# Small heads' attention outputs: values as stationary 32-column tiles on four strips, turned back before the division

## What was changed

In the products the values become the stationary operand: a tile of 32 columns that begins at the head's values (the columns behind the head's own belong to its neighbours), written to the strip of 32 partitions that belongs to the head; the turned probabilities are the moving operand, 128 columns. Up to four units of a sequence fill one bank (`w`). ScalarE copies the bank to SBUF, TensorE turns it back 128x128 block by block into the bank `o`, and VectorE divides from there, one step later than before. In the stream of the last group the calls of `keep_busy` in the attention (bf16 products that nothing reads) are taken out. MAIN_ORDER and SIDE_AT are written anew.

```diff
+            def head_products(st, tag, u, turned_probs):
+                per, d1 = SMALL[tag]
+                b, q = u // per, u % per
+                for h in range(4):
+                    at = ((b * per + q) * 4 + h) * d1
+                    last = mm(bank(st, (tag, "w", b))[32 * h:32 * h + 32, q * T:q * T + T], value_row[tag][:, at:at + 32],
+                              turned_probs[:, h * T:h * T + T], start=True, stop=True)
+                return last
+
+            def heads_back(i, st, tag, b):
+                wait_emptied(pe, i, st, (tag, "w", b))
+                for q in range(SMALL[tag][0]):
+                    last = nc.tensor.transpose(bank(st, (tag, "o", b))[:, q * T:q * T + T], outs_at[st][:, q, :], ident[:, :])
+                last.then_inc(filled[st], 1)
...
-                        for h in range(4):
-                            at = (q * 4 + h) * d1
-                            last = mm(bank(SIDE, (tag, "o", b))[:, at:at + d1], s_probsT[:, n, h * 128:h * 128 + 128],
-                                      value[:, b, q * 4 + h, :], start=True, stop=True)
+                        last = head_products(SIDE, tag, u, s_probsT[:, n, :])
...
+                    if j and 2 * j % per == 0:
+                        heads_back(i, SIDE, tag, 2 * j // per - 1)
                     yield
                 outputs(PAIRS[tag] - 1)
+                yield
+                heads_back(i, SIDE, tag, G - 1)
                 yield
...
                 for j in range(PAIRS[tag]):
-                    keep_busy(4, 4)
                     turns(j)
+                    if j >= 2 and 2 * (j - 1) % per == 0:
+                        heads_back(i, LAST, tag, 2 * (j - 1) // per - 1)
                     yield
-                    keep_busy(0, 4)
                     if j:
                         outputs(j - 1)
...
+                    if j and 2 * j % per == 0:
+                        take(i, SIDE, (tag, "w", 2 * j // per - 1), outs_at[SIDE][:, 0:per, :], ACT.Copy, width=per * T,
+                             view=lambda s: s.rearrange("p (q n) -> p q n", n=T))
                     yield
...
-                    o = bank(SIDE, (tag, "o", b))[:, 0:heads * d1].rearrange("p (h d) -> p h d", d=d1)
+                    o = bank(SIDE, (tag, "o", b))[:, 0:heads * 32].rearrange("p (h d) -> p h d", d=32)
...
-SIDE_AT = (5, 5, 6, 9, 11, 14, 17, 17, 21, 23, 32, 33, 35, 36, 40, 44, 47, 47, 52, 52, 55, 58, 61, 63, 65, 67,
...
+SIDE_AT = (0, 3, 4, 5, 8, 8, 10, 10, 12, 15, 16, 19, 21, 24, 26, 29, 33, 40, 42, 48, 49, 53, 56, 59, 62, 65,
...
-MAIN_ORDER = ("i0 i1 aq0 ak0 aq1 mk av10 as0 av00 ak1 av11 ax0 ak2 ax1 av01 as1 av02 aq2 av03 ax2 at0 ax3 at1 "
...
+MAIN_ORDER = ("i0 av00 aq0 mk ak0 aq1 as0 ak1 av10 aq2 av01 as1 av11 av02 ax0 ak2 i1 ax1 aq3 ax2 at0 at1 as2 "
...
```

More of the change, by code:

```diff
@@ L48 @@
 UNITS = C0 * G // 2
-MAIN_ORDER = ("i0 i1 aq0 ak0 aq1 mk av10 as0 av00 ak1 av11 ax0 ak2 ax1 av01 as1 av02 aq2 av03 ax2 at0 ax3 at1 "
[5 rows of a table removed]
-              "ct10 ct11 cs7 co5 cx13 cx14 cx15 ct12 ct13 ct14 co6 ct15 co7 y2 r2 n2 f0 f1 f2 f3 y3 r3 n3").split()
+MAIN_ORDER = ("i0 av00 aq0 mk ak0 aq1 as0 ak1 av10 aq2 av01 as1 av11 av02 ax0 ak2 i1 ax1 aq3 ax2 at0 at1 as2 "
[5 rows of a table added]
+              "co4 cx13 ct11 cs7 co5 cx14 cx15 ct12 ct13 ct14 co6 ct15 co7 y2 r2 n2 f0 f1 f2 f3 y3 r3 n3").split()
 def main_items(name):
@@ L152, in attention @@
             if j and j % per == 0:
-                order.append(((tag, "o", j // per - 1), 7, "D"))
+                order.append(((tag, "w", j // per - 1), 7, "A"))
             if j < PAIRS[tag]:
                 order.extend(((tag, "t", 2 * j + n), 5 + n, "AD"[n]) for n in range(2))
+            if j and j % per == 0:
+                order.append(((tag, "o", j // per - 1), 7, "D"))
     order += [(("l1", "q"), 5, "D"), (("l1", "k"), 6, "A"), (("l1", "v"), 7, "D")]
@@ L206, in attention @@
             order.extend(((tag, "t", 2 * j + n), (5, 6, 0, 1)[2 * (j % 2) + n], "AD"[n]) for n in range(2))
+            if j >= 2 and (j - 1) % per == 0:
+                order.append(((tag, "o", (j - 1) // per - 1), 7, "D"))
             scalar.extend([(tag, "s", 2 * j + 2)] if j + 1 < pairs else [])
@@ L210, in attention @@
             if j and j % per == 0:
-                order.append(((tag, "o", j // per - 1), 7, "D"))
+                order.append(((tag, "w", j // per - 1), 7, "A"))
+                scalar.append((tag, "w", j // per - 1))
             if j + 2 < pairs:
                 scores(j + 2)
+        if (pairs - 1) % per == 0:
+            order.append(((tag, "o", G - 2), 7, "D"))
+        order.append(((tag, "w", G - 1), 7, "A"))
+        scalar.append((tag, "w", G - 1))
         order.append(((tag, "o", G - 1), 7, "D"))
@@ L397, in build_program @@
         kx = sb("kx", [128, 4, GT])
-        l1v = sb("l1v", [128, G, H1, D1 + 1])
+        l1v_row = sb("l1v", [128, G * H1 * (D1 + 1) + 32])
+        l1v = l1v_row[:, 0:G * H1 * (D1 + 1)].rearrange("p (g h d) -> p g h d", g=G, h=H1)
         l2v = sb("l2v", [128, G, 129])
-        l3v = sb("l3v", [128, G, H3, D3 + 1])
+        l3v_row = sb("l3v", [128, G * H3 * (D3 + 1) + 32])
+        l3v = l3v_row[:, 0:G * H3 * (D3 + 1)].rearrange("p (g h d) -> p g h d", g=G, h=H3)
+        value_row = {"l1": l1v_row, "l3": l3v_row}
         x1T = sb("x1T", [128, GT])
@@ L441, in build_program @@
         l3b_last = queries[:, 1, :]
+        outs_at = {SIDE: l2v[:, :, 0:T], LAST: probsT[:, 2, :].rearrange("p (q n) -> p q n", q=G)}
         x2_all = sb("x2_all", [128, T, B])
@@ L614, in _ @@
             link(P.memset(minus_half[:, :], -0.5))
+            link(P.memset(l1v_row[:, G * H1 * (D1 + 1):], 0.0))
+            link(P.memset(l3v_row[:, G * H3 * (D3 + 1):], 0.0))
             link(P.memset(l1v[:, :, :, D1:D1 + 1], 1.0))
@@ L666, in side @@
                     yield
-                for _ in range(3 * PAIRS["l1"] + 1):
+                for _ in range(3 * PAIRS["l1"] + 2):
                     yield
@@ L700, in side @@
                 yield
-                for _ in range(3 * PAIRS["l3"] + 1):
+                for _ in range(3 * PAIRS["l3"] + 2):
                     yield
@@ L721, in last @@
                 yield
-                for _ in range(2 * PAIRS["l1"] + 2):
+                for _ in range(2 * PAIRS["l1"] + 3):
                     yield
@@ L751, in last @@
                 yield
-                for _ in range(2 * PAIRS["l3"] + 2):
+                for _ in range(2 * PAIRS["l3"] + 3):
                     yield
@@ L928, in main, with attention_small @@
                     yield
-            def attention_small(i, tag, value):
+            def head_products(st, tag, u, turned_probs):
[11 more added lines that the diff above has]
+                last.then_inc(filled[st], 1)
+            def attention_small(i, tag):
                 per, d1 = SMALL[tag]
@@ L997, in side @@
                 wait_emptied(pe, i, SIDE, ("l1", "v"))
-                yield from attention_small(i, "l1", l1v)
+                yield from attention_small(i, "l1")
                 for blk, q_src, kv_src in (("en", c2T, c2T), ("d0", x1T, x1T), ("d1", x_side, encT)):
@@ L1069, in side @@
                 wait_emptied(pe, i, SIDE, ("l3", "q"))
-                yield from attention_small(i, "l3", l3v)
+                yield from attention_small(i, "l3")
                 turn4(SIDE, ("l3", "ot"), lambda b: token(tok, b))
@@ L1116, in hold, with attention_last @@
                         wait_emptied(pe, i, st, st.before[name])
-            def attention_last(i, tag, value, spread_keys):
+            def attention_last(i, tag, spread_keys):
                 per, d1 = SMALL[tag]
@@ L1145, in outputs @@
                         if q == 0:
[L1146 to L1151, removed]
+                            hold(i, LAST, (tag, "w", b))
+                        last = head_products(LAST, tag, u, last_probsT[j % 2][:, n, :])
                     if q == per - 1:
@@ L1167, in attention_last @@
                     yield
+                if 2 * (PAIRS[tag] - 1) % per == 0:
+                    heads_back(i, LAST, tag, G - 2)
                 outputs(PAIRS[tag] - 1)
+                yield
+                heads_back(i, LAST, tag, G - 1)
                 yield
@@ L1205, in last @@
                 wait_emptied(pe, i, LAST, ("l1", "v"))
-                yield from attention_last(i, "l1", l1v, kx)
+                yield from attention_last(i, "l1", kx)
                 one(LAST, ("d0", "q"), square("d0", "q"), x1T[:, :])
@@ L1289, in last @@
                 wait_emptied(pe, i, AHEAD, ("l3", "v"))
-                yield from attention_last(i, "l3", l3v, kx_l3)
+                yield from attention_last(i, "l3", kx_l3)
                 turn4(LAST, ("l3", "ot"), lambda b: token(tok, b))
@@ L1474, in attention_small @@
             def attention_small(i, tag, before):
+                per = SMALL[tag][0]
                 for j in range(PAIRS[tag]):
@@ L1481, in attention_small @@
```

(18 more changed lines are left out.)

## The program it belongs to

```python
def _L1_xattn_ref(queries, keys, values, attention_mask, Wq, bq, Wk, bk, Wv, bv):
    ...
    qh, kh, vh = (_split_heads(q), _split_heads(k), _split_heads(v))
    score = jnp.einsum('bhqd,bhkd->bhqk', qh, kh) / jnp.sqrt(jnp.float32(HD))
    row_mask = (attention_mask == 0)[:, None, :, None]
    score = jnp.where(row_mask, jnp.float32(-1000000000.0), score)
    attn = jax.nn.softmax(score, axis=-1)
    a = jnp.einsum('bhqk,bhkd->bhqd', attn, vh)
    ...
def _L3_xattn_ref(...):
    def _mha(q_in, kv_in, W_qkv, b_qkv, W_o, b_o):
        ...
        scores = jnp.einsum('bhqd,bhkd->bhqk', q, k) * (1.0 / np.sqrt(HD))
        attn = jax.nn.softmax(scores, axis=-1)
        out = jnp.einsum('bhqk,bhkd->bhqd', attn, v)
        ...
x = _L0_xattn_ref(x, ctx_1024, ...)   # 16 heads of 64, two attentions and a feed-forward
x = _L1_xattn_ref(x, ctx_1024, ...)
x = _L2_xattn_ref(x, ctx_1024, ...)   # linear attention
x = _L3_xattn_ref(x, ctx_1024, ...)   # attention, then a scan over the tokens
```

## Baseline

| what | value |
|---|---|
| time, median of 3 runs | 2217.58 us (2214.26 to 2228.29) |
| time of the profiled execution | 2213.33 us |
| its span, first to last instruction | 2211.6 us |
| TensorE matmul (PE), busy | 1986.4 us, 90% |
| VectorE (DVE), busy | 1327.3 us, 60% |
| ScalarE (ACT), busy | 1092.1 us, 49% |
| mean granted TensorE clock | 0.963 |

### Its profile

The page is one execution under the profiler, slowest core; times in us unless marked ns, Lnnn a source line. Parts: engine busy times, 40 slices in busy tenths (PEclk is TensorE's granted clock), DMA queues, the critical chain, the costliest instruction groups (busy, mean ns, idle before and its releaser), DMA issues.

```text
span 2211.6 us, 35787 instructions
## 1 busy us (share of the span) xinstructions
PE 1986.4 (90%) x13457; PEld 1345.8 (61%) x13457; DVE 1327.3 (60%) x3612; ACT 1092.1 (49%) x3794; POOL 237.2 (11%) x261
## 2 busy tenths in 40 slices
PE   6877998999889998999889998999889998988799
PEld 3545675756666675656656675756666665656455
DVE  3544666676675666676675667676675667554410
ACT  3452744647363744647363744647362735533222
POOL 0001012010211012010211012010211011010100
PEclk9989999999999999999999999999999999987999
DMA  6000000000000000000000000000000000000001
GB/s 188 1 1 16 2 1 1 1 16 1 1 1 14 4 1 1 1 16 1 1 2 10 8 2 1 1 16 1 1 1 5 2 1 1 1 1 1 1 13 27
DMA packets 25138, 20.13 MB, mean 9 GB/s; under 512 B 2243, under 2 KB 22791, under 8 KB 24967
## 3 DMA queue, kind: packets, MB, share of 16 engines
q1 hardware_dynamic: 24966, 17.83, 2.9%
HBM read 15.73 MB, written 2.10 MB: 8 GB/s over the span
## 4 chain that ended last, share of the span: by engine, by line
PE 68%; DVE 20%; ACT 6%; issue 3%; POOL 1%; SPq 1%; DMA 0%; POOLq 0%; DVEq 0%; ACTq 0%
PE ps L810 17%; PE ps L818 10%; PE ps L955 6%; PE ps L858 5%; PE ps L882 4%; PE ps L942 4%; PE ps L868 4%; PE ps L969 3%; ACT probs L1441 3%; PE ps L806 3%; DVE neg_max L1688 2%; PE ps L800 2%; PE ps L854 2%; PE ps L1389 2%; DVE stats L1695 2%
## 5 line engine op out<-in xcount | busy, mean ns | idle before, releaser
L1441 ACT ACTIVATE probs<-ps,neg_max 128x128 f32<-128x128 f32 x1024 | 360.6, 380 | 220.5 <-DVE neg_max L1688 220.5
L1688 DVE TENSOR_REDUCE neg_max<-ps 128x4 f32<-128x512 f32 x256 | 164.7, 685 | 130.0 <-PE ps L858 129.9
L1441 ACT ACTIVATION_READ_ACCUMULATOR probs<-ps,neg_max 128x1 f32 x1024 | 224.6, 219 | 0.0
L632 POOL TENSOR_TENSOR rstd<-var_eps,minus_half 128x4 f32<-128x4 f32 x88 | 90.2, 1025 | 1112.3 <-DVE var_eps L1701 1112.3
L1441 ACT ACTIVATE s_probs<-ps,s_max 128x128 f32<-128x128 f32 x672 | 185.4, 422 | 28.5 <-DVE s_max L1688 28.1
L1695 DVE BATCH_NORM_STATS2 stats<-ps 128x6 f32<-128x128 f32 x352 | 78.2, 284 | 200.7 <-PE ps L818 192.1
L1435 ACT ACTIVATE probsT<-ps 128x512 f32<-128x512 f32 x262 | 163.3, 633 | 70.2 <-PE ps L868 67.8
L1730 DVE TENSOR_TENSOR probs<-probs,inv 128x512 f32<-128x512 f32 x256 | 177.3, 693 | 8.8
L868 PE MATMUL ps<-ident,probs 128*128 128x128 f32 x1024 | 162.1, 285 | 22.3 <-ACT probsT L1435 8.6
L868 PEld LDWEIGHTS ps<-ident,probs 128*128 128x128 f32 x1024 | 121.8, 147 | 76.7 <-issue 38.2
L858 PEld LDWEIGHTS ps<-keys,queries 64*128 64x128 f32 x2048 | 128.9, 193 | 55.9 <-issue 55.9
(11 more groups left out here) (294 smaller groups left out, 3608.6 us busy)
## 6 DMA issues: line engine op xcount, KB each, us to landing
x_in<-in_x SPq DMA_DIRECT2D x8, 256.0 KB, 4.2
c_in<-in_ctx SPq DMA_DIRECT2D x8, 256.0 KB, 4.7
skip_in<-in_mask_BxS_ik SPq DMA_DIRECT2D x8, 256.0 KB, 4.0
out<-headsT SPq DMA_DIRECT2D x28, 64.0 KB, 1.8
valid_in<-in_mask_BxS_bf SPq DMA_DIRECT2D x8, 64.0 KB, 3.2
w_qkv_sa<-in_L_xattn_sa_wq SPq DMA_DIRECT2D x1, 512.0 KB
w_qkv_sa<-in_L_xattn_sa_wk SPq DMA_DIRECT2D x1, 512.0 KB
w_qkv_sa<-in_L_xattn_sa_wv SPq DMA_DIRECT2D x1, 512.0 KB
```

The source lines that it names most:

```text
L1441: last = A(dst[:, u % dst.shape[1], h * 128:h * 128 + 128], bank(st, (tag, "s", u))[:, h * 128:h * 128 + 128], ACT.Exp, bias=src_max[:, u ...
L1688: V.tensor_reduce(dst[:, u % 2, :], bank(st, (tag, "s", u)).rearrange("p (h k) -> p h k", h=4), AX.X, ALU.max, negate=True).then_inc(max_r ...
```

## Forecast, written ahead of the run

TensorE was taken to bound the changed stretches: 115 us less of products minus 24 of turns nets 91, four fifths realised gives 73, plus about 7 in the last group, 80 us in all: 2137 us, range 2090 to 2185.

## Measured

Run time went down by 4.5%.

The changed kernel takes 2123.84 us (median of four runs, 2116.41 to 2124.64) against 2220.48 us before (2214.26 to 2228.29) on the same chip: a ratio of 0.9546, 95% interval 0.9523 to 0.9569, or 96.6 us less.

A forecast was written before the change was run, and what follows sets the result against it.

The forecast's parts named there:

- TensorE sets the length of the passes: Stretches where the change acts: TensorE, busy 237.89 of 260 us, bounds them, so work taken from it shortens the pass.
- the added copies and the longer way to the division: ScalarE evictions and the path to VectorE's division: said to lie in engines with room, 139.02 and 174.77 of 260 us busy.
- The price of a product: Small heads' product records after the change: 45 ns if four strips overlap better, 70 ns at the two-strip price.
- The net of the products: Seven double passes: 115 us less of products minus 24 us of turns, 91 us net; 58 at the worse price.
- The old cost: Products before the change: sixteen records in 2.09 us, 1.045 us a unit, 175 us for 168 units.
- A turn back: Added TensorE turns, 24 a pass: 0.145 us each, 24 us in seven passes.
- the place given to the order: Instruction order in the passes: work taken from TensorE shortens the pass unless the new order stalls it; no size given.
- The count of four fifths as realised: Seven passes: 73 us of the 91 us net come out, since ScalarE and VectorE waits also stand on the chain.
- The last group: Final stretch, where the fillers go and the clock is already at 0.89: about 7 us less.
- The rival of the prediction: Products: strips do not overlap, 134 ns a record, nothing saved, costs added, about 2250 us; chance of slower 0.05.

## Afterwards

### Why the prediction's time was right, and its reason only in part

The prediction was 2137 us in a range of 2090 to 2185; the kernel takes 2123.84, and 80 us less were forecast where 96.6 were measured. The main cause of the outcome is a pair: the new products take 78.4 us net from TensorE in the seven double passes (products 164.23 to 56.51 us, less 29.35 us of turns back), and only the order tables written for them let this come out as time. The new products under the old tables took 2226.93 us, the old products under the new tables 2259.10, both together 2123.84, where before was 2220.48. Split by the trace of the seven passes, in us, each against the kernel before:

| | products | turns back | TensorE's other records | TensorE idle | time of the seven passes |
|---|---|---|---|---|---|
| new products, old tables | -108.3 | +30.3 | +11.8 | +80.0 | +13.8 |
| old products, new tables | +10.1 | 0 | +38.2 | +9.2 | +57.5 |
| both, the change | -107.7 | +29.4 | -16.3 | +16.5 | -78.2 |

The two halves fail in different ways. With the new products under the old tables TensorE waits: idle time grows by 80.0 us. With the old products under the new tables it hardly waits more, but it runs at the lower of its two clock levels (1.2 GHz) for 172.8 us of the seven passes in place of 80.6, and its records cost 48.3 us more; most of these falls come right after a bunch of old products. With both parts of the change it is 20.5 us. So under these tables the new products pay twice: by their own shorter time and by a clock that falls less often. Under the new tables the exchange of the products alone made the seven passes 135.7 us shorter: 117.9 us less of products, 54.5 us less in TensorE's other records, 29.4 us more of turns back and 7.3 us more idle time. That the clock accounts for all of the 54.5 us is not shown. Nor were tables searched anew for the old products, so how much such a search alone would have given is open.

- **That TensorE sets the length of the passes** was half right, because it depends on the order. With every product issued twice under the new tables, 38.8 us more of TensorE's work cost 32.8 us, about 0.85; the same edit under the old tables cost 10.5 us for at least 25.0 us of work, 0.42 or less. Work taken away under the old tables came back as waits of the small heads' steps: 37.4 us more before the turns of the probabilities, which had been hidden behind the old, longer products; 27.0 us before products whose bank was still being divided; 12.0 us before the turn back, behind the copy. That the added copies and the longer way to the division lie in engines with room, as the prediction had it, holds under the new tables alone, where the first two waits are 9.6 and 2.3 us and the third is gone.
- **The price of a product** was right. Forecast was 45 ns a record if four strips overlap, measured 42 (56.51/1344). With all four on one strip the record took 122 ns and the kernel 2220.33 us, so the strips are what makes it cheap. The Trainium skill's page "TensorE: Matmul & The Clock Gate", section "Measured speedup vs the span model", gives 2.38 times for three column tiles of 512 columns; on four strips and 128 columns it is 122/42 = 2.9 times here.
- **The net of the products** was too large, 91 us against 78.4. The old cost was taken from one piece of the chain, 2.09 us for sixteen records, 1.045 us a unit; over all seven passes it was 164.23/168 = 0.98 us. A turn back was priced like the turns of the probabilities, 0.145 us; it took 29.35/168 = 0.175 us.
- **The step that failed** is the place given to the order, as something that could only stall: "work taken from it shortens the pass unless the new order stalls it". The opposite holds here: the old order stalls the new work (80.0 us more idle time), and the new order is what realises it. The count of four fifths as realised, by contrast, was near what waits took under the new tables: TensorE's idle time grew by 16.5 us, a fifth of 78.4.
- **Two terms were missing.** The first pass, which has no small heads, became 7.6 us shorter with the change, and 6.5 us shorter (207.9 against 214.4 us) when only the tables were exchanged. And TensorE's other records cost 16.3 us less in the seven passes, where the granted clock went from 0.98 to 0.99.
- **The last group** was put at 7 us; from the last mask to the end it became 2.9 us shorter. TensorE's busy time fell by 18.6 us there, and its idle time grew by 15.7, of which 7.5 + 1.8 + 1.7 = 11.0 us are waits of the new products for the division and of the turns back for the copy.
- **That the sum came out is luck.** Of the 88.7 us that the traces show, the net of the products less the idle time gives 61.9, where 73 were forecast, and the last group 2.9 in place of 7. The 15 us too many were more than made up for by the two terms that the prediction did not have, 16.3 and 7.6 us.
- **The rival of the prediction**, that strips do not overlap and the kernel ends at about 2250 us, did not occur. With all four heads' products written to one strip, which leaves out three heads' outputs, the time was 2220.33 us, that of before. The record was 122 ns and not 134, and the 28.3 us of the turns back were made up for by 28.2 us less in TensorE's other records, at a granted clock of 1.00 in place of 0.98.

### What to carry to other kernels

In a kernel whose engines each follow one fixed interleaved order, a change to the work and the order it runs in are one change: measure work that was taken away under an order fitted to it, or a good change will look worthless (here 2226.93 against 2123.84 us). Where the busiest engine gets rid of work, ask what that work was hiding; a wait of 4.2 us became one of 41.6 us by a saving just ahead of it. Small products whose moving side is narrow (9 or 17 columns here) can be worth exchanging, with each output on its own strip of partitions, even with a copy and a turn back to pay: 164.23 us of products became 56.51, plus 29.35 us of turns back.

### What the runs showed of the hardware that was not expected

- More products in a row over the four strips are cheaper each. The sixteen records of a step's two units cost 42 ns each on average; with every product issued twice, thirty-two in a row, the mean was 94.95/2688 = 35 ns, so that the added ones cost (94.95 - 56.51)/1344 = 28.6 ns each.
- The order alone moves the granted clock. Over the seven passes the old products had 0.98 under the old tables and 0.95 under the new. The same other TensorE records cost 1600.65 - 164.23 = 1436.4 us before and 1648.94 - 174.37 = 1474.6 us with the new tables alone.
- So does the form of the products. Added up over the seven passes, TensorE was at its lower clock level (granted clock 0.5, 1.2 GHz) for 80.6 us with the old products under the old tables and for 172.8 us under the new ones. 16 of 21 and 29 of 36 of these falls came out of stretches in which it had hardly paused and had run a bunch of old products. With the new products under the new tables it was 20.5 us, and 6.8 us with all of them on one strip, where they were busy as long as the old ones (163.86 against 164.23 us); these falls came after stretches in which TensorE had waited. What in the bunches of old products brings the clock down, and what in the order decides how often, was not tried.
